# Relative stores issued by GpSimd, and the last logits ahead of the third V projection

### Which function is being tuned?

```python
rel = np.clip(r[:, None] - r[None, :], -64, 64) + 64
q, k, v = (proj(Wq), proj(Wk), proj(Wv))            # 16 heads of 32
a_q, a_k, a_v = Eq[rel], Ek[rel], Ev[rel]
content = einsum('bhld,bhmd->bhlm', q, k)
rel_k = einsum('bhld,lmd->bhlm', q, a_k)
rel_q = einsum('bhmd,lmd->bhlm', k, a_q)
pos_pos = einsum('lmd,lmd->lm', a_q, a_k)
attn = softmax((content + rel_k + rel_q + pos_pos) / hd ** 0.5)
out = einsum('bhlm,bhmd->bhld', attn, v) + einsum('bhlm,lmd->bhld', attn, a_v)
```

### What was edited?

The 32 stores move from SyncE to GpSimd, with the same addresses and semaphores. SyncE keeps the loads and their waits. GpSimd issues rounds 0 to 11, then does its weight subtraction `weight_lo(3)`, then waits for the fifth load (`rq_in_2`) and issues rounds 12 and 13, then for the sixth (`rk_in_2`) and issues rounds 14 and 15. On TensorE `logits(3)` goes ahead of `values2(2, 0)`, and on ScalarE `exp2(2)` ahead of the copy of that projection.

```diff
--- before.py
+++ after.py
@@ -193,6 +193,15 @@
             base = (n + 2) % SLOTS * SLOT
             return ring[:, base:base + 2 * ROWS].rearrange("p (g j w) -> p g j w", g=2, j=J)
 
+        def rel_store(engine, n):
+            kind = n // 2 % 2
+            engine.wait_ge(s["rk_evac" if kind else "rq_evac"], n // 4 * 2 + n % 2 + 1)
+            first = (n // 4 + kind * C) * LG * GROUP + 4 * (n % 2) * GROUP
+            for side in range(2):
+                dst = bass.AP(scratch.tensor, first + side * GROUP, [[PITCH, SIDE], [2 * GROUP, 2], [1, ROWS]])
+                src = staged(n)[side * SIDE:(side + 1) * SIDE].rearrange("p g j w -> p g (j w)")
+                engine.dma_start(dst, src).then_inc(s[f"rel_out_{n % SLOTS}"], 16)
+
         def slot_landed(engine, *slots):
             for slot in slots:
                 n = (slot - 2) % SLOTS
@@ -316,16 +325,6 @@
                     sp.wait_ge(s["wq2_lo"], 1)
                 load(weight_raw(n), a[WEIGHTS[n][0]], "wodd_in" if n in (1, 3) else "wraw_in")
 
-            def rel_store(n):
-
-                kind = n // 2 % 2
-                sp.wait_ge(s["rk_evac" if kind else "rq_evac"], n // 4 * 2 + n % 2 + 1)
-                first = (n // 4 + kind * C) * LG * GROUP + 4 * (n % 2) * GROUP
-                for side in range(2):
-                    dst = bass.AP(scratch.tensor, first + side * GROUP, [[PITCH, SIDE], [2 * GROUP, 2], [1, ROWS]])
-                    src = staged(n)[side * SIDE:(side + 1) * SIDE]
-                    load(dst, src.rearrange("p g j w -> p g (j w)"), f"rel_out_{n % SLOTS}")
-
             def rel_load(kind, u):
 
                 for n in (4 * u + 2 * kind, 4 * u + 2 * kind + 1):
@@ -340,19 +339,11 @@
             for n in range(4):
                 weight_load(n)
 
-            for n in range(4):
-                rel_store(n)
             for u in range(C):
                 if u == 3:
                     sp.wait_ge(s["lg_psum"], 1)
                 rel_load(0, u)
-                if u < C - 1:
-                    rel_store(4 * u + 4)
-                    rel_store(4 * u + 5)
                 rel_load(1, u)
-                if u < C - 1:
-                    rel_store(4 * u + 6)
-                    rel_store(4 * u + 7)
             weight_load(4)
             sp.wait_ge(s["lg_psum"], 3)
             load(ev_rel, a["EvRel"], "wkb_ev_in")
@@ -818,8 +809,8 @@
             logits(2)
             values2(1, 1)
             attention_t(1)
+            logits(3)
             values2(2, 0)
-            logits(3)
             attention_t(2)
             values2(3, 1)
 
@@ -1278,8 +1269,8 @@
             exp2(1)
             values2(1, 1)
             at_copy(1)
+            exp2(2)
             values2(2, 0)
-            exp2(2)
             at_copy(2)
             exp2(3)
             at_copy(3)
@@ -1461,7 +1452,15 @@
             pool.tensor_copy(w_hi[:, 0], raw[:]).then_inc(s["wsplit_hi"], 1)
             pool.wait_ge(s["wsplit_hi"], 3)
             pool.tensor_tensor(w_lo[:, 0, 0:2], raw[:, 0:2], w_hi[:, 0, 0:2], ALU.subtract).then_inc(s["wsplit_lo"], 1)
+            for n in range(12):
+                rel_store(pool, n)
             weight_lo(3)
+            pool.wait_ge(s["rq_in_2"], 16)
+            rel_store(pool, 12)
+            rel_store(pool, 13)
+            pool.wait_ge(s["rk_in_2"], 16)
+            rel_store(pool, 14)
+            rel_store(pool, 15)
             pool.memset(m_all[:], 0.0).then_inc(s["zero_done"], 1)
             pool.wait_ge(s["sub2"], C + 1)
             weight_lo(4)
```

### What does the profiler show before the change?

One profiled execution on the slowest core, in us unless ns is written; L12 is line 12 of the kernel. 1 busy time (PEld: TensorE's weight loads), 2 busy tenths in 40 slices (PEclk: granted clock), 3 DMA queues, 4 the chain that ended last, 5 costly groups with the idle time before them and its releaser, 6 DMA issues.

```text
span 715.2 us, 17800 instructions
## 1 busy us (share of the span) xinstructions
PE 700.5 (98%) x7769; PEld 560.0 (78%) x7769; DVE 628.7 (88%) x515; ACT 487.2 (68%) x696; POOL 506.8 (71%) x285
## 2 busy tenths in 40 slices
PE   8999999999999999999999999999999999999988
PEld 7787887888888888888888888888667667878776
DVE  6888999999999999999999999999996467977795
ACT  5578768686776867777686777768653446735682
POOL 2663989999999999999999999996894020054400
PEclk9999999999999999999999999999999999999999
DMA  8411010101101010110101011010003799621101
GB/s 329 149 50 38 22 61 2 60 2 60 60 2 60 2 60 1 60 60 2 61 1 61 6 55 60 1 60 1 2 1 119 237 363 372 246 105 60 60 1 60
DMA packets 15934, 53.93 MB, mean 75 GB/s; under 512 B 1905, under 2 KB 2417, under 8 KB 12529
## 3 DMA queue, kind: packets, MB, share of 16 engines
q1 hardware_dynamic: 15856, 52.80, 20.7%
HBM read 42.38 MB, written 10.42 MB: 74 GB/s over the span
## 4 chain that ended last, share of the span: by engine, by line
PE 76%; DVE 15%; ACT 4%; issue 3%; DMA 2%; POOL 0%; SPq 0%; DVEq 0%; POOLq 0%; ACTq 0%
PE ps L478 20%; PE ps L501 19%; PE ps L522 8%; PE ps L545 7%; PE ps L400 3%; DVE extra L1574 3%; DVE extra L1603 2%; DVE s_buf L1596 2%; DVE ps L1603 2%; PE ps L599 2%; PE ps L456 2%; PE ps L411 2%; PE ps L879 2%; PE ps L392 2%; PE ps L748 1%
## 5 line engine op out<-in xcount | busy, mean ns | idle before, releaser
L1417 POOL TENSOR_TENSOR s_buf<-s_buf,r_all 128x1024 f32<-128x1024 f32 x92 | 195.1, 2159 | 2.4 <-DVE r_all L1616 2.4
L1071 ACT COPY s_buf<-ps 128x1024 f32<-128x1024 f32 x128 | 123.2, 1015 | 31.2 <-PE ps L522 31.2
L1087 ACT ACTIVATE s_buf<-s_buf 128x1024 f32<-128x1024 f32 x128 | 133.8, 1063 | 7.8 <-DVE s_buf L1596 7.8
L1574 DVE TENSOR_REDUCE extra<-s_buf 128x128 f32<-128x2048 f32 x48 | 109.3, 2277 | 4.6 <-ACT s_buf L1071 4.6
L1596 DVE TENSOR_TENSOR s_buf<-s_buf,ps 128x2048 f32<-128x2048 f32 x48 | 106.9, 2283 | 0.5
L1384 POOL TENSOR_TENSOR v_buf<-v_buf,extra 128x512 f32<-128x512 f32 x64 | 80.9, 1296 | 7.9 <-ACT v_buf L1063 7.9
L1603 DVE TENSOR_REDUCE ps<-s_buf 128x128 f32<-128x4096 f32 (+1 forms) x16 | 67.6, 4227 | 15.3 <-ACT s_buf L1087 15.3
L1063 ACT COPY v_buf<-ps 128x512 f32<-128x512 f32 x64 | 37.6, 587 | 63.9 <-PE ps L501 63.1
L522 PEld LDWEIGHTS ps<-q_t,k_t 32*128 32x128 f32 x2048 | 63.0, 186 | 18.7 <-issue 17.3
L522 PE MATMUL ps<-q_t,k_t 32*128 32x128 f32 x2048 | 75.1, 283 | 0.2
L1603 DVE TENSOR_REDUCE extra<-s_buf 128x128 f32<-128x2048 f32 x32 | 72.9, 2277 | 0.9 <-ACT s_buf L1087 0.9
(11 more groups left out here) (275 smaller groups left out, 1483.0 us busy)
## 6 DMA issues: line engine op xcount, KB each, us to landing
rel_scratch<-blocks SPq DMA_DIRECT2D x32, 286.0 KB, 7.8
extra<-in_ctxT SPq DMA_DIRECT2D x8, 1024.0 KB, 4.9
s_buf<-rel_scratch SPq DMA_DIRECT2D x7, 1114.0 KB, 9.3
raw<-in_ctxT SPq DMA_DIRECT2D x7, 1024.0 KB, 4.9
s_buf<-in_Wv SPq DMA_DIRECT2D x2, 1024.0 KB, 9.9
raw<-in_Wq SPq DMA_DIRECT2D x2, 1024.0 KB, 7.1
extra<-in_EvRel SPq DMA_DIRECT2D x1, 2048.0 KB, 11.9
extra<-rel_scratch SPq DMA_DIRECT2D x1, 1114.0 KB, 8.5
```

The costliest lines, as they stand in the source:

```text
L1071: copy(piece(t, 2 * w + u).rearrange("p e (u n) -> p (e u) n", u=2), ps[:, 2 * u:2 * u + 2, :]).then_inc(s["s_evac"], 1)
L1087: nc.scalar.activation(piece(t, p), piece(t, p), ACT.Exp).then_inc(s["exp_done"], 1)
L1417: pool.tensor_tensor(part, part, spread(r_all, 4), ALU.mult).then_inc(s["attn_pool"], 1)
L1574: nc.vector.tensor_reduce(m_ps if k == 0 else m_next[:, k % 2, :], over_pairs(t, 2 * k, 2), AX.XY, ALU.max).then_inc(s["max_done"], 1)
```

### What were the times without the change?

| what | before |
|---|---|
| time, median of 3 runs | 717.24 us (716.63 to 718.69) |
| span of the profiled execution | 715.2 us |
| TensorE busy (PE) | 700.5 us, 98% |
| VectorE, ScalarE, GpSimd busy | 628.7, 487.2, 506.8 us |
| DMA moved | 53.93 MB, mean 75 GB/s |
| stores to the scratch, 32 issues | 286 KB each, median 7.8 us from issue to landing |
| loads from it into s_buf, 7 issues | 1,114 KB each, median 9.3 us |

### What did the forecast say?

The prediction took the 16 DMA engines as full up to about 600 us, with TensorE losing little. A new wait of 0.8 less 0.5 us gave +0.3, plus 0.3 us for a late load: 717.8 us, range 716.0 to 721.6.

### Did it help?

New time over old: 1.0113, so slower.

| what | before | after |
|---|---|---|
| time, median | 716.99 us (716.63 to 718.69) | 725.09 us (724.22 to 726.44) |
| ratio | 1 | 1.0113, 95% interval 1.0095 to 1.0130 |
| span of the profiled execution | 715.2 us | 724.1 us |
| stores, median from issue to landing | 7.8 us | 6.3 us |
| loads into s_buf, median | 9.3 us | 10.8 us |

The kernel is slower by 1.1%, 8.1 us. The profiled execution took 725.91 us.

The account below looks back on a forecast made before the run.

Parts of the forecast that it names:

- when the seventh load lands: Second attention, ahead of the last logits: load lands at 606 to 607 us, shrinking TensorE's 0.96 us wait to about 0.5.
- the four stores whose issue took 4.99 us: SyncE's queue before the change: the seventh load was issued at 600.84 us, behind four stores taking 4.99 us to issue.
- The rival that was named: Last logits: slower GpSimd stores, load at 610 us, projection behind it, new 0.77 us wait; about 721 us; slower by over 0.3%: 0.28.
- GpSimd's issues cost nothing: First twelve rounds: 24 issues at SyncE's 1.25 us last 30 us, to about 585.4, just when the subtraction is due at 585.87.
- The new wait on the copy: Third V projection directly ahead of the transposes that need its bank copied away: a new wait like the 0.77 us.
- the low ceiling: TensorE's wait ahead of the last logits: faster could gain at most 0.96 us; faster by over 0.3% had chance 0.08.

### Why was the prediction wrong?

It forecast 717.8 us, hardly any change, and the kernel took 725.09 us, above its range of 716.0 to 721.6.

**Main cause of the outcome.** The stores of rounds 12 and 13 now wait until the fifth load has landed (the hold), and the seventh load needs them: it lands at 612.9 us instead of 610.0. In the same change the third V projection, 3 us of work that TensorE did during that wait, moved behind the last logits. TensorE stands empty for 5.97 us instead of 0.96, and then runs the last logits at half clock. With GpSimd's wait for the fifth load taken away and all else kept, the kernel took 718.75 us, 6.3 us less; in its profiled execution the seventh load landed at 609.8 us, 3.1 us earlier. With the old order put back and the hold kept it took 720.86 us, 4.2 us less.

In the profiled executions the time from the end of the second group's transposes to the start of the third group's grew from 6.8 to 15.4 us, by 8.6. Of that 5.0 is the longer wait (5.97 - 0.96), 2.5 the last logits at a granted clock of 0.50 (5.63 us against 3.10), 0.7 the new wait of the transposes for ScalarE's copy of the projection, and the remaining 0.3 is in the projection and in how records overlap. Ahead of this stretch TensorE was 0.65 us late, mostly from a new wait of 0.56 us for the third load.

**Step that failed: when the seventh load lands.** The prediction put the fifth load's landing at 592 us and the seventh's at 606 to 607, just when TensorE wants it at 606.1. They landed at 596.13 and 612.89 us. Of these some 6.4 us of lateness, 4.1 are the fifth load: for its 592 us the prediction gave no working, and it could be issued only at 587.34 us, when the last store of round 9 had landed, 10.19 us after it was issued. The other 2.3 us are behind it, where not 14 to 15 us passed but 16.8: the wait of GpSimd and its issues to 598.8 us, the stores' landing at 603.44, and 9.38 us of load beside the last stores. The prediction had summed bytes at the full rate, 386 GB/s, over a chain in which each transfer waits for the last to land; the engines moved 334 GB/s at 590 to 600 us and 318 at 600 to 605.

The prediction also misread what held the seventh load before the change. It named the four stores whose issue took 4.99 us, but these were issued by 600.4 us. The load waited for the stores of rounds 12 and 13, which SyncE had issued right behind the issue of the fifth load, not behind its landing:

```profile
...
589.17 0.37 SPq L275 DMA_DIRECT2D extra<-rel_scratch  x1
589.58 3.52 SPq L275 DMA_DIRECT2D rel_scratch<-blocks  x4
...
```

The last of these four was issued at 592.5 us and took 8.3 us to land, and the load went out at 600.84. After the change that store was issued at 598.21 us. In the profiled execution with GpSimd issuing all stores, without the hold and in the old order, the seventh load landed at 607.8 us, close to the forecast, and the sixth at 604.18. With the hold the sixth landed at 599.0 and the seventh at 612.9: the hold brought one load forward by 5 us and put the next one back by 5.

**The rival that was named came half true.** As the strongest way to slower the prediction gave slower issues or landings of GpSimd's stores, a load at 610 us and 721 us. What it says of the order happened: the projection behind the late load, plus the wait on the copy. Its reason for the late load did not: GpSimd's issues took 0.59 us each, the stores' median to landing fell from 7.8 to 6.3 us, and the load was late through the hold. The swap of the order alone, with SyncE issuing all stores, shows what a load at 610 us costs: load at 609.7 us, wait 3.44 us, 720.62 us. The rest of the way to 725 is the further 3 us of lateness and the lower clock, for which the prediction had no term.

**What held.** That GpSimd's issues cost nothing: two took 1.17 us, so each less than half of the 1.25 us that the prediction took over from SyncE, and its subtraction began at 586.05 us against 585.87. The new wait on the copy: 0.72 us against 0.77 forecast. And the low ceiling: no variant was faster than the kernel before. With GpSimd issuing all stores, without the hold and in the old order, the kernel took 718.00 us against 716.49 (ratio 1.0016, interval 1.0004 to 1.0027). In its profiled execution the last logits waited for no load; the third group's transposes instead waited for the exponential behind the sixth load, and started at 613.23 us against 613.14 before.

**What a second queue gave.** With GpSimd issuing all stores and nothing else changed, the stores' median from issue to landing fell from 7.8 to 7.3 us and that of the loads rose from 9.3 to 11.5. In the change, with the hold, they were 6.3 and 10.8, so most of the stores' gain goes with the hold and not with the queue. The Trainium skill, "DMA: Bandwidth & Descriptors", section "Issuing engines are not separate DMA queues", says that transfers of all issuing engines end up on the same 16 engines and interleave, so that a second issuer saves only the time of issuing. The trace agrees that they share: at 572 to 581 us the share was 1.02 before and 1.03 after, and as stores landed sooner, loads landed later. The rate there rose from 356 to 381 GB/s, and the time gained nothing.

**What stays open.** With GpSimd issuing, the second logits in five of six traces waited 0.5 to 1.5 us for the third load, which they did not before, and in three of them the clock fell there. This is the likely source of the last 0.16%, but no run isolated it. With GpSimd issuing all stores and nothing else changed, five executions with a mean granted clock of 0.999 or 1.0 took 715.8 to 718.0 us, and five with 0.997 or 0.998 took 718.0 to 719.4. The hold alone with SyncE issuing was not tried.

### What carries over to other kernels?

Where each load needs stores that themselves wait for an earlier load, sum the landings one after the other with durations from a loaded queue, and not the bytes at the peak rate. Work that stands ahead of a late wait is its filling: before moving it behind, check that the awaited transfer now lands at least that much earlier. A hold that brings one load forward can pay for it with the next load, as here 5 us with 5 us, so look at which of them the bounding engine meets first.

### What did the runs show of the hardware that was not expected?

Behind 5.97 us of empty TensorE the granted clock was 0.50 (the lower level, 1.2 GHz) for the next 5.6 us of work, which cost 2.5 us. Behind waits of about 3.4 us it fell in one profiled execution (3.41 us, the sixteen transposes took 3.36 us) and not in another (3.44 us, they took 1.97). Ahead of the second logits it fell behind two short waits close together: behind 1.27 and 0.81 us the sixteen transposes took 3.47 us, behind 1.27 and 0.56 us they took 1.97. The Trainium skill, "TensorE: Matmul & The Clock Gate", section "What's actually happening", says that the throttled state is the default and activity releases it; the trace agrees as far as the release goes: the clock came back to 1.0 in the work that followed (1.00 from 622 to 636 us).

GpSimd's issue of a store of 286 KB took 0.59 us, and SyncE's four had taken 4.99 us with their waits. With GpSimd's wait for the fifth load taken away, the last store of rounds 12 and 13 was issued 5.9 us earlier and landed only 1.4 us earlier (9.73 us to land against 5.23). Full engines are not all of the reason: their share was 1.02 at 590 to 600 us, but 0.18 at 600 to 602, and the store landed at 602.06. Why it took so long stays open.
